# Masked attention with a residual layer norm: VectorE's epilogue steps moved, and the low parts of the weights computed on GpSimd

### What is the reference?

```python
lQ = masked_x @ Wlq;  lK = x @ Wlk;  lV = x @ Wlv + blv          # x, masked_x: 4096 x 256, float32
gQ, gK, gV = masked_x @ Wgq, x_bar @ Wgk, x_bar @ Wgv + bgv       # x_bar: the mean row of x
es, eV = masked_x @ Wes, masked_x @ Wev + bev
local_scores = where(adj, lQ @ lK.T / 16, -1e9)                    # 4096 x 4096
global_scores = gQ @ gK.T / 16
max_score = maximum(max(local_scores, 1), maximum(global_scores, es))
le, ge, ee = (exp(s - max_score) for s in (local_scores, global_scores, es))
denom = sum(le, 1) + ge + ee
res = le / denom @ lV + ge / denom * gV + ee / denom * eV
result = layernorm(x + maximum(res, masked_x))                     # by row, eps 1e-5
```

### Which lines change?

Three things change in the attention.

- GpSimd computes `p_lo` for the groups that it reaches in steps before the last score step; the last four groups stay on VectorE, which there also waits until the earlier low parts are done. The refill of a `ring` slot follows on GpSimd as before.
- On VectorE, `base` moves from the step `GB + 3` to `GB + 4`, the first `add_part` of a block from `GB + 5` to `GB + 4`, and `moments` from `GB + 7` to `GB + 8`.
- On GpSimd, `inverse_std` moves from `GB + 8` to `GB + 9`.

```diff
 # VectorE: low_parts (now only for the last four groups)
                 if g > 1:
                     dve.wait_ge(pv_done, g - 1)
+                dve.wait_ge(lo_ready, g)
                 nc.vector.tensor_tensor(p_lo[:, g % 2], ring[:, g % GB], p_hi[:, g % 2], ALU.subtract).then_inc(lo_ready, 1)
...
 # VectorE: the loop over steps
-                if LAG_EXP <= t < NG + LAG_EXP:
+                if NG <= t < NG + LAG_EXP:
                     low_parts(t - LAG_EXP)
                 if (e := first_of(t, GB)) is not None:
                     row_max(e)
-                if (e := first_of(t, GB + 3)) is not None:
+                if (e := first_of(t, GB + 4)) is not None:
                     base(e)
-                if (e := first_of(t, GB + 5)) is not None:
                     add_part(2 * e)
                 if (e := first_of(t, GB + 6)) is not None:
                     add_part(2 * e + 1)
                     merge(e)
-                if (e := first_of(t, GB + 7)) is not None:
+                if (e := first_of(t, GB + 8)) is not None:
                     moments(e)
                 if (e := first_of(t, GB + 9)) is not None:
                     norm_shift(e)
...
 # GpSimd
+            def low_parts(g):
+                pool.wait_ge(hi_ready, g + 1)
+                if g > 1:
+                    pool.wait_ge(pv_done, g - 1)
+                nc.gpsimd.tensor_tensor(p_lo[:, g % 2], ring[:, g % GB], p_hi[:, g % 2], ALU.subtract).then_inc(lo_ready, 1)
...
             for t in range(STEPS + 6):
                 if LAG_EXP <= t < NG + LAG_EXP:
+                    if t < NG:
+                        low_parts(t - LAG_EXP)
                     refill(t - LAG_EXP)
-                if (e := first_of(t, GB + 8)) is not None:
+                if (e := first_of(t, GB + 9)) is not None:
                     inverse_std(e)
```

### Where does the old version spend its time?

How to read it: one execution, slowest core, us unless ns; L and a number is a source line. 1 busy time by engine, 2 the same in 40 slices (tenths; PEclk the granted TensorE clock), 3 DMA queues, 4 the chain that set the end, 5 groups by cost and what they waited for, 6 DMA issues and landing times. The chain is left out here.

```text
span 897.0 us, 16466 instructions
## 1 busy us (share of the span) xinstructions
PE 840.7 (94%) x6790; PEld 825.8 (92%) x6790; DVE 760.4 (85%) x902; ACT 372.7 (42%) x508; POOL 178.1 (20%) x200
## 2 busy tenths in 40 slices
PE   7999999999999999999999999999999999999975
PEld 6898989899999999998999999999989999999975
DVE  5853798998989899899989898998989898989983
ACT  5543234244534434353435344343534353443443
POOL 5400221121121221211221221211112212212000
PEclk9999999999999999999999999999999999999988
DMA  8278111111011212121110112121211101110101
GB/s 286 83 251 268 48 49 48 48 47 61 25 48 36 72 36 72 36 60 48 55 52 25 48 44 65 37 71 36 60 48 55 53 25 48 48 60 24 59 13 36
DMA packets 40585, 57.92 MB, mean 65 GB/s; under 512 B 3520, under 2 KB 22080, under 8 KB 40512
## 3 DMA queue, kind: packets, MB, share of 16 engines
q1 hardware_dynamic: 40240, 56.64, 20.2%
q10 hardware_dynamic: 272, 0.26, 0.1%
HBM read 44.24 MB, written 12.65 MB: 63 GB/s over the span
## 5 line engine op out<-in xcount | busy, mean ns | idle before, releaser
L626 PE MATMUL s_ps<-q_in,k_hi 128*128 128x256 f32 x2048 | 373.4, 282 | 1.3 <-PEq L109 1.3
L658 PE MATMUL o_ps<-v_hi,p_hi 128*128 128x258 f32 x1024 | 297.6, 291 | 22.0 <-ACT part L848 21.3
L626 PEld LDWEIGHTS s_ps<-q_in,k_hi 128*128 128x128 f32 x2048 | 315.5, 188 | 1.4 <-issue 1.4
L660 PE MATMUL o_ps<-v_hi,p_lo 128*128 128x258 f32 x1024 | 290.5, 284 | 0.0
L659 PE MATMUL o_ps<-v_lo,p_hi 128*128 128x256 f32 x1024 | 289.6, 283 | 0.0
L626 PE MATMUL s_ps<-q_in,k_lo 128*128 128x256 f32 x1024 | 288.4, 282 | 0.0
L875 POOL MEMSET ring<- 128x1024 f32 x128 | 121.7, 954 | 651.2 <-DVE p_lo L725 596.0
L825 ACT ACTIVATE p_hi<-ring 128x1024 fp32r<-128x1024 f32 x128 | 135.8, 1061 | 232.4 <-PE o_ps L660 231.2
L821 ACT ACTIVATE ring<-ring 128x1024 f32<-128x1024 f32 x128 | 134.7, 1052 | 202.3 <-DVE ring L719 202.3
L658 PEld LDWEIGHTS o_ps<-v_hi,p_hi 128*128 128x128 f32 x1024 | 195.5, 191 | 25.0 <-issue 24.1
L725 DVE TENSOR_TENSOR p_lo<-ring,p_hi 128x1024 fp32r<-128x1024 f32 x128 | 156.6, 1224 | 69.9 <-ACT p_hi L825 68.7
(11 more groups left out here) (102 smaller groups left out, 579.7 us busy)
## 6 DMA issues: line engine op xcount, KB each, us to landing
mask_in<-in_mask SPq DMA_DIRECT2D x64, 256.0 KB, 2.8
self_values<-e_out SPq DMA_DIRECT2D x16, 260.0 KB, 2.8
e_in<-self_values SPq DMA_DIRECT2D x16, 260.0 KB, 2.7
stage<-in_xT SPq DMA_DIRECT2D x8, 512.0 KB, 6.9
stage<-in_mxT SPq DMA_DIRECT2D x8, 512.0 KB, 4.3
queries<-q_out SPq DMA_DIRECT2D x16, 256.0 KB, 3.5
q_raw<-queries SPq DMA_DIRECT2D x16, 256.0 KB, 3.1
mx_in<-in_mx SPq DMA_DIRECT2D x16, 256.0 KB, 3.6
```

Of the source, the lines that this page charges most:

```text
L626: last = nc.tensor.matmul(s_ps[:, j % 2, QB * k:QB * (k + 1)], a[:, c, at], q_in[:, b % 2, h, c], start=(n == 0), stop=(n == len(steps) - 1))
L658: nc.tensor.matmul(o[:, 0:VW], p_hi[:, p % 2, at], v_hi[:, tile], start=first, stop=False)
L660: last = nc.tensor.matmul(o[:, 0:VW], p_lo[:, p % 2, at], v_hi[:, tile], start=False, stop=final)
```

### How long did it take before?

| before | |
|---|---|
| median of 3 runs | 896.6 us (896.42 to 896.67) |
| the profiled execution: its own time, and its span | 898.7 us, 897.0 us |
| TensorE matmuls, busy | 840.7 us (94%), granted clock 0.99 |
| VectorE, busy | 760.4 us (85%) |
| ScalarE, busy | 372.7 us (42%) |
| GpSimd, busy | 178.1 us (20%) |
| TensorE busy from 400 to 600 us | 192.0 of 200 us |

### Faster or slower?

Run time went up by 8.5%.

The changed kernel takes 972.7 us (971.7 to 974.1) against 896.6 us before: 1.0845 times as long, 95% interval 1.0828 to 1.0862. The profiled execution has a span of 970.9 us.

What follows compares the result with a forecast made beforehand. The prediction took TensorE to bound the attention, with waits for the copy and the reduction to be removed. From 896.6 us it took 33 us and added 2 us for losses: 866 us, 80% range 861 to 875.

Steps and rivals of the forecast that it cites:

- What bounds the kernel, and what the change could bring: Attention loop: TensorE bounds it; its waits for ScalarE's copy and VectorE's reduction go, some 33 us gained.
- GpSimd's own time: GpSimd's steps in the loop: 2.6 to 3.3 us a low part, 3.5 to 4.2 us with refill, of 6 us.
- the allowance of 2 us: Loss added to the sum: 2 us for VectorE's delayed norm tail and slower VectorE work beside GpSimd.
- VectorE's wait behind GpSimd's low part: Norm tail, once per block: nearly uses up the slack to the next fold; shares the 2 us allowed.
- slower VectorE work beside GpSimd: VectorE instructions running while GpSimd works: somewhat slower, with no size of its own within the 2 us allowed.
- The other side: Loop: engines slow each other, GpSimd steps exceed 6 us, TensorE waits for low parts; about 905 us; chance slower 0.08.

### Why was the prediction wrong?

**Main cause.** While GpSimd's subtraction of the low parts reads SBUF, a VectorE instruction with two inputs from SBUF that begins after it stands still until it has ended. That costs the changed kernel 112.7 us: 972.7 us as it is, 860.0 us where GpSimd fills the same buffer with a constant for the same time and reads nothing. The fold of the running maximum, two such instructions at the end of each chunk of four groups, is held in 29 of 32 cases: its first half takes 2.72 to 2.92 us in place of 0.69 us, or its second some 2.46 us in place of 0.42 us. TensorE waits for the fold, 72.0 us in all, and after the waits of 3.03 us its clock is halved.

The Trainium skill states this in "SBUF — State Buffer", section "Who interferes with whom": a VectorE instruction with two SBUF inputs contends with a GpSimd instruction that reads SBUF and not with one that only writes it; it calls such contention an exclusive lock, and says that the order of issue decides who blocks. By that rule a stretched duration is the rest of the subtraction plus the instruction's own time; the traces agree to within 0.16 us (a first half that began 0.28 us into a subtraction of 2.45 us ended 0.55 us after it, its own time being 0.69 us), and with fills in its place it was back at 0.69 us.

**What bounds the kernel, and what the change could bring: right.** The prediction took TensorE's waits for the copies and for the reduction, 31.8 us in its sample and 33 us in all, as the gain once VectorE no longer formed the low parts. With the reading taken away, and all else as changed, 3.6 us of such waits and of waits for the fold were left from 200 to 850 us, and the kernel took 860.0 us, ratio to before 0.9594; the prediction had 866 us.

**GpSimd's own time: about right.** It was put at 2.6 to 3.3 us a low part and, with the refill of the buffer slot that follows, 3.5 to 4.2 us a step; the low part took 2.48 us and the refill 0.96 us, just under both. TensorE waited once in the whole kernel for a low part of GpSimd (0.8 us).

**The step that failed** is the allowance of 2 us, the only loss in the sum. It was to cover VectorE's wait behind GpSimd's low part at the end of a block's normalisation, and slower VectorE work beside GpSimd. Both were mis-sized, because they act together.

- Slower VectorE work: 112.7 us by the kernel with fills. The trace of before held it in small: 15 running maxima that met GpSimd's subtraction of the queries took 1.48 us, one of them 2.07 us, where all others took 1.23 us. Among the groups it showed only as a mean of 1290 ns beside 1225 ns for the maximum of the same size that never met it (from 200 to 850 us), and the prediction had no step for why.
- VectorE's wait before `norm_shift`, its last step of the normalisation, which needs GpSimd's `inverse_std`: the prediction saw that it would nearly use up the slack to the next fold. It took 4.8 us a block, and with `inverse_std` ahead of the low part instead of behind it the kernel took 893.2 us, 79.5 us less. But the kernel with fills has the same wait, 65.2 us from 200 to 850 us, and TensorE lost nothing by it. So the wait costs what it does because it brings the running maximum and the fold into subtractions.

**The other side, as named, was right in its beginning and wrong in its path and size.** It had the engines slowing each other until GpSimd needed over 6 us a step and TensorE waited for low parts, about 905 us. They did slow each other, but GpSimd's low part took 2.92 us at most. VectorE was the one that mattered, and TensorE waited for the fold.

**The clock was not in the sum.** Half of the loss in the profiled execution, 36.9 of 73.9 us, is added matmul time, at a lower granted clock (0.94 against 0.99): after 12 of the 14 waits of 3.03 us it stood at 0.50 for 6.8 us, after the other two for 3.4 us. The Trainium skill, "TensorE: Matmul & The Clock Gate", Part 1, has two clocks, 1.2 and 2.4 GHz; the 0.50 and 1.00 of these rows are those two.

**The moves were no help by themselves.** With the steps moved and the low parts left on VectorE the kernel took 901.5 us (1.0049 times before): TensorE no longer waited for the copies, but it did for the fold, 29.4 us from 200 to 850 us. With the low parts on GpSimd and the steps left where they were it took 916.6 us, and there the addition before the copy was the one held (2.72 us for 0.69 us). With the fold made by one reduction with a single input, and all else as changed, it took 903.6 us: that one place is worth 69 us of the 76 us lost against before, though the reduction costs 1.97 us for the 1.12 us of the two instructions that it replaces.

GpSimd is held in turn by VectorE. Its subtraction of the queries took 2.06 us in 14 of 15 blocks of the changed kernel, against 1.29 us before: there it began some 0.9 us before the end of a running maximum, and in no block of the kernel before did it begin inside one. TensorE's only wait for a low part of GpSimd is still the one of 0.8 us. What stays open is how the 112.7 us divide among the held instructions; only the fold was taken out by itself.

### What carries over to other kernels?

Before work goes from VectorE to GpSimd, sort the VectorE instructions that will run beside it by where their inputs lie: those with two inputs from SBUF are held for the rest of a GpSimd instruction that reads SBUF (here a subtraction) if they begin after it, those with one (here a reduction), or with one of two in PSUM (here the mask and the shift), are not. Then look which of them stand in front of TensorE, and price each at the whole length of the GpSimd instruction. Two groups of the same operation and size with different means, as 1290 and 1225 ns here, are worth a look at the single instructions.

### What did the runs show of the hardware that was not expected?

- A VectorE instruction held by GpSimd is recorded as busy for the whole time: the page shows a longer instruction (2.92 us in place of 0.69 us) and no wait.
- Fills on GpSimd, which only write, held no VectorE instruction: 0.69 us for the fold's first half and 1.23 us for the running maximum in all rows.
- TensorE's granted clock fell to 0.50 at every wait of 3.03 us, in the kernel with only the low parts moved at 12 of the 15 waits of 2.4 us, and with `inverse_std` ahead at three of the 13 waits of 1.6 to 1.8 us between 200 and 850 us. It fell late: at 469.9 us in a wait that ended at 470.8 us, and at 415.2 us after one that had ended at 414.1 us.
- A maximum over four values that lie 1024 bytes apart took VectorE 1.97 us for 1024 values a partition; an elementwise maximum of 1024 took 1.23 us.
